# Layer 0 of a two-layer transformer: ternary arithmetic, key moves and projections put elsewhere

**Profile.** The page is one execution under the profiler, slowest core; times in us unless marked ns, Lnnn a source line. Parts: engine busy times, 40 slices in busy tenths (PEclk is TensorE's granted clock), DMA queues, the critical chain, the costliest instruction groups (busy, mean ns, idle before and its releaser), DMA issues. The chain is left out here.

```text
span 413.9 us, 7146 instructions; the slowest of 8 cores (407.9 to 413.9 us)
## 1 busy us (share of the span) xinstructions
PE 378.8 (92%) x2642; PEld 237.7 (57%) x2642; DVE 290.7 (70%) x495; ACT 217.2 (52%) x369; POOL 130.3 (31%) x112
## 2 busy tenths in 40 slices
PE   8989899899999999899899899399899999999986
PEld 8754444444544544446688677366466565565575
DVE  3535866747788788114757688539999999997863
ACT  1321232355676677885366647276465465678421
POOL 0008995000000000000167003137564564587300
PEclk9996855558999999999999999799999999999999
DMA  6745230340143000000490046604543944631010
GB/s 202 247 109 120 40 64 2 63 80 16 26 75 58 5 2 2 4 2 2 137 352 23 0 108 153 170 17 107 126 103 89 250 100 103 160 89 38 25 52 25
DMA packets 21741, 34.62 MB, mean 84 GB/s; under 512 B 5128, under 2 KB 12296, under 8 KB 21580
## 3 DMA queue, kind: packets, MB, share of 16 engines
q1 hardware_dynamic: 20908, 33.38, 31.7%
q10 hardware_dynamic: 800, 0.80, 0.8%
HBM read 14.96 MB, written 0.72 MB: 38 GB/s over the span
## 5 line engine op out<-in xcount | busy, mean ns | idle before, releaser
L639 ACT ACTIVATE a_probs<-psum 128x512 f32<-128x512 f32 (+2 forms) x160 | 78.9, 561 | 52.7 <-PE psum L706 29.5
L533 DVE TENSOR_REDUCE a_part_max<-psum 128x2 f32<-128x1024 f32 (+2 forms) x80 | 86.5, 1115 | 23.7 <-PE psum L706 11.8
L1320 ACT ACTIVATE arena<-psum 128x896 f32<-128x896 f32 (+4 forms) x48 | 38.9, 811 | 47.8 <-PE psum L1589 47.2
L1286 POOL TENSOR_TENSOR arena<-arena,keep_sb 128x128 f32<-128x128 f32 x64 | 51.2, 818 | 30.3 <-ACT arena L1342 30.3
L1410 DVE TENSOR_TENSOR arena<-arena 128x896 f32<-128x896 f32 (+6 forms) x52 | 48.2, 927 | 3.5 <-PE psum L1610 1.2
L698 PE MATMUL psum<-a_q,a_k 50*128 50x512 f32 (+3 forms) x192 | 43.4, 467 | 4.8 <-ACT a_probs L639 3.0
L795 PE MATMUL psum<-a_probs,a_values 128*17 128x512 f32 (+3 forms) x384 | 45.6, 553 | 1.0 <-ACT a_out_sb L651 1.0
L698 PE MATMUL psum<-a_k,a_q 48*128 48x512 f32 (+3 forms) x192 | 44.6, 490 | 1.9 <-DVEq L552 0.8
L1962 POOL CAST keys_hh<-arena 112x1024 fp32r<-112x1024 f32 x1 | 1.0, 1038 | 137.7 <-DMA arena<-key_aux 137.7
L1588 PE MATMUL psum<-queries,keys_hh 128*128 128x512 f32 (+4 forms) x96 | 37.0, 390 | 7.1 <-DMA queries<-a_q_low 6.3
L698 PEld LDWEIGHTS psum<-a_q,a_k 50*128 50x128 f32 x192 | 20.9, 206 | 38.9 <-ACT a_probs L639 35.7
(11 more groups left out here) (191 smaller groups left out, 676.5 us busy)
## 6 DMA issues: line engine op xcount, KB each, us to landing
keys_hh<-a_k_high SPq DMA_DIRECT2D x26, 128.0 KB, 2.4
queries<-a_q_high SPq DMA_DIRECT2D x26, 128.0 KB, 2.3
a_raw<-w SPq DMA_DIRECT2D x3, 768.0 KB, 10.1
arena<-wq SPq DMA_DIRECT2D x1, 2048.0 KB, 13.2
a_wo<-wo SPq DMA_DIRECT2D x8, 256.0 KB, 2.8
queries<-a_q_low SPq DMA_DIRECT2D x13, 128.0 KB, 2.4
keys_la<-a_k_low SPq DMA_DIRECT2D x12, 128.0 KB, 2.4
rows<-x SPq DMA_DIRECT2D x4, 256.0 KB, 6.4
```

The source lines that it names most:

```text
L533: nc.vector.reduce_max(part_max[:, u % 2, s, :, pair:pair + per, qb], scores, AXIS.X).then_inc(free, 1)
L639: nc.scalar.activation(to[:, pair:pair + per, par, :], score_bank(c, par, per * (512 - q0)).rearrange("k (b n) -> k b n", b=per), ACT.Exp, ...
L1286: nc.gpsimd.tensor_tensor(part, part, keep[:, :].unsqueeze(1).broadcast_to([P, REP, OB]), ALU.mult).then_inc(masks_done, 1)
L1320: nc.scalar.activation(to, scores, ACT.Tanh, scale=1.0 / (30.0 * HD1 ** 0.5)).then_inc(tanhs_done, 1)
```

**Starting point.**

| what | before |
| --- | --- |
| median of 3 runs | 414.24 us |
| the profiled execution, its time | 415.74 us |
| its span, slowest core (core 0) | 413.9 us, mean granted clock 0.926 |
| spans of the other cores | 407.9 to 413.1 us, clock 0.930 to 0.950 |
| TensorE busy | 378.8 us, 92% |
| VectorE busy | 290.7 us, 70% |
| ScalarE busy | 217.2 us, 52% |
| GpSimd busy | 130.3 us, 31% |

**Computes.**

```python
x = x + _L0_attn_ref(_layernorm(x, axis=-1), L0_attn_wq, L0_attn_wk, L0_attn_wv, L0_attn_wo)
x = x + _L0_ffn_ref(_layernorm(x, axis=-1), L0_ffn_w1, L0_ffn_w3, L0_ffn_w2)
# attention
q = (x @ wq.T).reshape(b, s, H, HD).transpose(0, 2, 1, 3)      # k, v alike
scores = jnp.einsum('bhqd,bhkd->bhqk', q, k) / np.sqrt(HD)
scores = jnp.where(causal, scores, -jnp.inf)
prob = jax.nn.softmax(scores, axis=-1)
out = jnp.einsum('bhqk,bhkd->bhqd', prob, v)
# feed-forward
def ternary_quant(w):
    s = jnp.mean(jnp.abs(w))
    q = jnp.clip(jnp.round(w / s), -1.0, 1.0) * s
    return w + jax.lax.stop_gradient(q - w)
h1 = jnp.einsum('bsd,hd->bsh', x, w1q)
h3 = jnp.einsum('bsd,hd->bsh', x, w3q)
g = jax.nn.silu(h1) * h3
return jnp.einsum('bsh,dh->bsd', g, w2q)
```

**Patch.**

- The magnitudes are summed, and the scales and signs made, behind the maxima of the last unit. The signs are made by VectorE in two passes a matrix instead of three on GpSimd; one "scale" item serves all three matrices. The raw loads come after the maxima of unit 1 in the SyncE queue.
- The key moves of quad 0, half 1, go from ScalarE's queue to GpSimd's, those of quad 1 from SyncE's to GpSimd's.
- A projection of queries and keys is planned as two halves of 0.93 us each (one of the two contraction steps), between which other items can stand. While maxima of unit 0 are to be had, a projection is put behind them if it gains less than 0.5 us. The low part ("split") has a place of its own in the list.
- "busy" is gone from the list.

```diff
-    loaded = lambda u: (12500.0, 20000.0, 37000.0, 37000.0, 55000.0)[u] if u < 5 else 0.0
+    loaded = lambda u: (13500.0, 23500.0, 36000.0, 36000.0, 55000.0)[u] if u < 5 else 0.0
...
+        while splits and splits[0][0] <= pe:
+            split_next()
         if next_project < projections:
+            while splits and splits[0][1] <= next_project - 4:
+                split_next()
             start = max(pe, evacuated[next_project - 4] if next_project >= 4 else 0.0)
-            choices.append((start, 3, "project", None))
+            choices.append((start + PATIENCE * (u == 0 and pe > loaded(0)), 3, "project", None))
...
-        if scales:
-            pending.append((max(now, 12000.0), 0, scales[0]))
-        elif 0 in turns:
+        if u > last_unit and not turns and not summed:
+            order += [("sum", n) for n in range(3)]
+            dve = max(dve, pe) + 3 * 1750.0
+            summed.append(dve + HOP)
+        if summed and scales:
+            pending.append((max(now, summed[0]), 0, scales[0]))
+        if signs and not scales and dve <= pe:
+            order.append(("signs", signs.pop(0)))
+            dve = max(dve, pe) + 3400.0
+        if 0 in turns:
...
-        if next_project == projections and (next_couple == 0 or next_mix == len(groups)) and start - pe > BUSY + HOP:
-            order.append(("busy", int((start - pe - HOP) / BUSY)))
         if kind == "project":
-            order.append(("project", next_project))
-            if next_project in (0, 3):
-                order += [("sum", n) for n in ((0, 1) if next_project == 0 else (2,))]
-            pe = start + 1860.0
-            act = max(act, pe + HOP) + 600.0
-            evacuated.append(act + 900.0)
-            next_project += 1
+            start -= PATIENCE * (u == 0 and pe > loaded(0))
+            order.append(("project", next_project, half))
+            pe = start + (1860.0 if whole(next_project) else 930.0)
+            if half or whole(next_project):
+                act = max(act, pe + HOP) + 600.0
+                evacuated.append(act + HOP)
+                if not whole(next_project):
+                    splits.append((act + HOP, next_project))
+                next_project, half = next_project + 1, 0
+            else:
+                half = 1
...
-        SPREAD = {0: [(0, 0, (0, 1))], 1: [(0, 0, (2, 3))], 2: [(0, 1, range(QUAD))], 3: [(1, 0, (0,))], 4: [(1, 0, (1,))],
-                  5: [(1, 0, (2,))], 6: [(1, 0, (3,))], 7: [(1, 1, (0, 1))], 8: [(1, 1, (2, 3))]}
+        SPREAD = {0: [(0, 0, (0, 1))], 1: [(0, 0, (2, 3))], 2: [(0, 1, range(QUAD))]}
...
             def _(sp):
...
-                for n in range(3):
-                    sp.dma_start(raw[n][:, :], ternary[n][0].rearrange("p a b -> p (a b)")).then_inc(raw_in[n], 16)
...
+                put_max(sp, 0, (1,))
                 move_quad(1, Q)
-                put_max(sp, 0, (1,))
-                move_quad(1, K)
                 for u in range(1, NU):
                     put_max(sp, u)
+                    if u == 1:
+                        for n in range(3):
+                            sp.dma_start(raw[n][:, :], ternary[n][0].rearrange("p a b -> p (a b)")).then_inc(raw_in[n], 16)
...
             def _(pool):
...
-                for n, (_, signs) in enumerate(ternary):
-
-                    pool.wait_ge(scaled, 3 * n + 3)
-                    nc.gpsimd.tensor_scalar(signs, raw[n][:, :], half_scale[:, n:n + 1], None, ALU.is_gt).then_inc(sign_steps, 1)
-                    nc.gpsimd.tensor_scalar(raw[n][:, :], raw[n][:, :], minus_half[:, n:n + 1], None, ALU.is_lt)\
-                        .then_inc(sign_steps, 1)
-                    pool.wait_ge(sign_steps, 2 * n + 2)
-                    nc.gpsimd.tensor_tensor(signs, signs, raw[n][:, :], ALU.subtract).then_inc(signs_done, 1)
+                for part in range(2):
+                    move(pool, 0, (1,), K, part, moved_to=pool_moved[0])
+                for part in range(2):
+                    move(pool, 1, (0, 1), K, part, moved_to=pool_moved[1])
...
+                def take_signs(n):
+
+                    signs = ternary[n][1]
+                    dve.wait_ge(scaled, 3)
+                    nc.vector.tensor_scalar(signs, raw[n][:, :], minus_half[:, n:n + 1], None, ALU.is_lt).then_inc(sign_steps, 1)
+                    dve.wait_ge(sign_steps, n + 1)
+                    nc.vector.scalar_tensor_tensor(signs, raw[n][:, :], half_scale[:, n:n + 1], signs.bitcast(FP32), ALU.is_gt, ALU.subtract)\
+                        .then_inc(signs_done, 1)
...
-                    elif kind == "busy":
-                        pe.wait_ge(low_done, split_nth[NP - 2])
-                        keep_busy(4 + (NP - 2) % 4, rest[0])
```

More of the change, by code:

```diff
@@ L147, in three_pass, with merge @@
     return last
-def merge(units, maxes, couples, groups, group_of, projections):
+def merge(units, maxes, couples, groups, group_of, projections, whole):
     PE_COLUMN, MIX_COLUMN, DVE_COLUMN, ACT_COLUMN = 0.62, 1.75, 1.07, 0.75
-    HOP, MAX_LAG, BUSY = 200.0, 4300.0, 280.0
+    HOP, MAX_LAG, BUSY, PATIENCE = 200.0, 4300.0, 280.0, 500.0
     order = []
@@ L160, in merge @@
     next_max, next_couple, next_mix, next_project, items = [0, 0], 0, 0, 0, 0
+    half, splits, summed = 0, [], []
     turns, outs = [], []
     tail = [("pair", j) for j in range(4)]
-    scales = [("scale", n) for n in range(3)]
+    scales, signs = [("scale",)], [0, 1, 2]
     to_project, what_slot = [], {}
@@ L191, in ready_tail, with split_next @@
         return out_done.get(last_unit - 1 + entry[1] // 2)
+    def split_next():
+        nonlocal dve
+        ready, n = splits.pop(0)
+        order.append(("split", n))
+        dve = max(dve, ready) + 690.0
+        evacuated[n] = dve + HOP
     while True:
         choices = []
+        u, i = next_max
+        while splits and splits[0][0] <= pe:
+            split_next()
         if next_project < projections:
+            while splits and splits[0][1] <= next_project - 4:
+                split_next()
             start = max(pe, evacuated[next_project - 4] if next_project >= 4 else 0.0)
-            choices.append((start, 3, "project", None))
+            choices.append((start + PATIENCE * (u == 0 and pe > loaded(0)), 3, "project", None))
         at = slot_free[items % 2]
         now = max(pe, at)
-        u, i = next_max
         pending = [(max(now, neg_at[t]), 0, ("turn", t)) for t in turns] + [(max(now, out_at[o]), 1, ("out", o)) for o in outs]
-        if scales:
-            pending.append((max(now, 12000.0), 0, scales[0]))
-        elif 0 in turns:
+        if u > last_unit and not turns and not summed:
[8 more added lines that the diff above has]
+        if 0 in turns:
             pass
@@ L207, in merge @@
             pending.append((max(now, loaded(u)), 2, ("max", u, i)))
-        elif not turns:
+        elif not turns and not scales:
             pending += [(max(now, ready_tail(entry)), 3, entry) for entry in tail if ready_tail(entry) is not None][:1]
@@ L229, in merge @@
         if not choices:
+            order += [("signs", n) for n in signs]
             return order, taken
         start, _, kind, what = min(choices, key=lambda c: (c[0], c[1]))
-        if next_project == projections and (next_couple == 0 or next_mix == len(groups)) and start - pe > BUSY + HOP:
-            order.append(("busy", int((start - pe - HOP) / BUSY)))
         if kind == "project":
-            order.append(("project", next_project))
-            if next_project in (0, 3):
-                order += [("sum", n) for n in ((0, 1) if next_project == 0 else (2,))]
-            pe = start + 1860.0
-            act = max(act, pe + HOP) + 600.0
-            evacuated.append(act + 900.0)
-            next_project += 1
+            start -= PATIENCE * (u == 0 and pe > loaded(0))
[9 more added lines that the diff above has]
+                half = 1
         elif kind == "couple":
+            while splits:
+                split_next()
             cu, kb, pair, per, q0 = couples[what]
@@ L372, in layer0_attention @@
         MOVES = 16 * QUAD * 6
+        pool_moved = [sem(f"pool_moved{n}") for n in range(2)]
+        pool_moves = {(0, 1): 0, (1, 0): 1, (1, 1): 1}
         def max_parts(half):
@@ L413, in layer0_attention @@
         part_nth = {PROJECTIONS[n][1:]: split_nth[n] for n in split_items}
-        ORDER, BANKS = merge(UNITS, MAXES, COUPLES, GROUPS, group_of, NP)
+        ORDER, BANKS = merge(UNITS, MAXES, COUPLES, GROUPS, group_of, NP, lambda n: n in value_items)
         ITEMS = [entry[1:] for entry in ORDER if entry[0] == "item"]
@@ L437, in layer0_attention, with move @@
         with nc.Block() as block:
-            def move(issuer, quad, halves, which, part, heads=range(QUAD)):
+            def move(issuer, quad, halves, which, part, heads=range(QUAD), moved_to=None):
                 nth = max(part_nth[quad, half] for half in halves)
@@ L452, in move @@
```

(46 more changed lines are left out.)

**Predicted.** Up to about 53 us the start was taken as bound by order, not arithmetic, and behind that by TensorE. Gains of 5 + 2 + 2.5 less 1, about 9 us, gave 405 us, range 396 to 413.

**Outcome.** Slower: a run takes 0.57% more time than it did.

The change made the kernel slightly slower: 416.27 us median of 20 runs, against 413.62 us median of 20 runs of the kernel before in the same sessions; the ratio is 1.0057, 95% interval 1.0031 to 1.0084. Forecast were 405 us, in a range of 396 to 413. A few executions in which one die ran at a lower clock (up to 435 us) are left out of every ratio.

What follows compares the result with a forecast made beforehand.

Steps and rivals of the forecast that it cites:

- The start: First 50 us: earlier row maxima, ones left out and less time at low clock, together 9.5 us gained.
- the first row maxima: Early path, unblocked by removing scales, reductions, raw loads and ones: maxima some 5 us earlier than 32.45 us.
- The fall of the clock to 0.52: TensorE from 33.4 to 38.7 us: half of these 5.3 us, some 2.5 us, gained as the standstill ahead goes.
- The tail: Behind the last maxima: added VectorE sums and passes mostly fit; 1 us charged for context or residual steps queued behind a pass.
- The ones: Early path: ten multiplications of ones, 2.9 us of TensorE, are removed, for 2 us gained.
- The other side: Slow GpSimd moves hold half 1's maxima; low clock earlier and 10 us longer, about 419 us; 0.12 for slower by over 1%.
- the long stretch at low clock: TensorE at granted clock 0.50, full from 60 to 70 us: taken to stay; up to 10 us more possible if it goes.

**Why the prediction was wrong.**

Forecast was 405 us, as a sum of about 9.5 us gained in the first 50 us and 1 us lost behind the last maxima. Measured was 416.27 us, a ratio of 1.0057. Most of the forecast gain came at the start, and the tail gave it back.

**The start, forecast 9.5 us earlier in the first 50 us.** Right in direction, too large in size. In the mean of the eight cores the first row maxima, forecast 5 us earlier, came 3.9 us earlier (28.54 against 32.44 us), and the first scores for exponentials 6.35 us earlier (45.78 against 52.13 us). The fall of the clock to 0.52 from 33 to 39 us, right behind a standstill of 2.66 us, is gone (0.96 from 30 to 40 us on the slowest core). GpSimd issued its moves in time, by 38.5 us. That the lead had grown to 8.74 us at the last unit's final row maximum (152.87 against 161.61 us), near the 9.5 us, is in part luck: 2.4 us of it came later, where the time at the lower clock was 30.3 us instead of 37.6 us, and the forecast had let this stretch stay as it was. Why it got shorter was not tested.

**The tail, forecast 1 us longer.** This step failed: it grew by 7.76 us, from 34.61 to 42.37 us between the last unit's final maximum and the first matmul of the feed-forward block. I asked only whether VectorE, busy for 7.86 of 20 us there, had room for the new passes. By the forecast's own figures it had not quite: 15.7 us of sums and signs stood against 12.1 us free. They took 13.6 us, 5.07 us for the sums and 2.83 us for each matrix, and on the slowest core they were spread over 29 us, from 161.6 to 190.6 us. No cost of the sums and of the first two matrices' signs was to be seen: with almost all columns left out of the sums and the signs off VectorE, the three pieces from the last maximum to the last mix kept their lengths to within 0.3 us (that kernel took 427.54 us, as its signs on GpSimd held up VectorE at the last normalisation; they also ran beside these pieces, so this is not a clean test). What I didn't look at is the order in which the new plan puts things, and which of the passes stands in front of an operation that TensorE waits for.

**The main cause: the plan puts the last unit's turn late.** The turn is the small transpose behind which the row maxima go by DMA into the query rows. The turn of the last maxima lost a tie in the plan, and those that followed, and went behind five items that it had stood in front of. It came 4.25 us after the maximum instead of 1.01. The items that had covered the way of the maxima to the query rows were used up, TensorE waited 2.3 us for them instead of 0.3, and behind this standstill its granted clock was 0.50, the lower level (1.2 GHz), from 166 to 176 us on the slowest core, and for 6.8 to 10.2 us on each of the eight. From the last maximum to the first scores of the last unit this cost 3.26 us (9.11 instead of 5.85 us), and from there to the last mix 2.4 us (19.66 instead of 17.26 us). With nothing changed but the rank of this turn, the kernel took 410.61 us, a ratio to the kernel before of 0.9911 (0.9867 to 0.9956) instead of 1.0057, and the stretch 3.9 us less. The Trainium skill ("TensorE: Matmul & The Clock Gate", section "What's actually happening") says that the throttled state is the default and activity releases it; the trace agrees, as the clock was 1.00 before the standstill and 0.50 behind it.

**The second cause: one pair of passes at the wrong place.** The third matrix's signs, 2.8 us on VectorE, stood in front of the reciprocal of the last output, and TensorE waited 1.6 us for it; with the turn repaired, 3.0 us. Moved behind the row normalisation, with the turn repaired too, they left a wait of 0.9 us: the time from the last mix to the feed-forward block fell from 14.67 to 11.23 us, and the stretch from the last maximum to 35.01 us, close to the 34.61 us of before. So the queueing that I charged with 1 us was real, for one of three pairs: it cost 3.4 us with the turn repaired. What it cost in the changed kernel as it stands was not measured alone; there this last piece had grown by 2.1 us in all.

**The ones, forecast 2 us gained by leaving them out.** These are the multiplications of ones in TensorE's gaps. As a gain of their own this is not shown. Put back alone, they shortened the time from the last mix to the feed-forward block by 1.6 us (13.61 to 12.04), and the fall of the clock that seven of the eight cores had there was gone; with turn and signs repaired the stretch was the same with them and without them (35.00 and 35.01 us), and no core had that fall. So they can take the place of shortening a wait there, and are not needed once it is short.

**The other side, 419 us by slow moves on GpSimd.** The time was near, the way was not: the first maxima and scores were not held up by the moves, and the long stretch at low clock became shorter (mean clock from 45 to 90 us 0.66, before 0.61). What I had put down as a risk at the start happened at the end, a hole without work in it and a low clock behind it.

With the two places repaired and the ones back, the kernel took 406.93 us, a ratio of 0.9807 (0.9770 to 0.9844): about 8 us gained, once the tail no longer takes the lead back. What the ones add to that in the time is open, as is why the changed kernel took 0.6% more than the kernel before, when the mean span of the cores was 410.1 us in both profiled executions.

**What to carry to other kernels.**

When a greedy plan orders the work, any change of its costs or items can reorder a far place; print the two plans side by side and look at what is left to cover each long wait, above all in the last round, where nothing comes behind to fill it. A free share of an engine is no licence for a pass of 3 us: ask for each one which operation stands right behind it in that engine's queue, and who waits for that. A lead won early must be followed through milestones on all cores to the end, before it is counted.

**What the runs showed of the hardware that was not expected.**

GpSimd's passes over SBUF can stop VectorE nearly whole. With the signs made by GpSimd at 161 to 196 us, four 128x256 subtractions and multiplications on VectorE took 13.48 us instead of 1.38 us, each in effect waiting for one of GpSimd's passes of 3.4 to 4.2 us, while reciprocals and reads from PSUM beside them kept their 0.26 and 0.42 us. The Trainium skill ("SBUF — State Buffer", section "SBUF: two separate sides") calls the port pair that both engines share "an exclusive lock" which the loser waits out; the trace agrees.

Small moves were issued faster from GpSimd than from ScalarE: in the changed kernel eight in 4.01 us, 0.50 us each, against 2.49 us for four, 0.62 us each, on ScalarE's queue in the kernel before.

A wait of 2.3 us behind two of 0.8 us and less was followed by 10 us at the lower clock, 166 to 176 us, although TensorE was busy for 9.38 us of these 10. All eight cores fell behind this wait, for 6.8 to 10.2 us. With that wait at 0.4 to 0.5 us most did not (mean clock of the cores 0.96 from 160 to 170 us), but not none: over the four kernels with the turn ahead, 5 of 32 cores fell there.

The length of the long stretch at the lower clock is no property of the kernel alone. On the eight cores of one execution, all with the same layer 0 to do, it came to between 17 and 41 us, and the last unit's final maximum, which comes behind it, to between 149.3 and 156.3 us.
